# Six store slots for shared rows, and an earlier register load on TensorE ahead of the expert loop

**Trace summary.** How to read it: one execution, slowest core, us unless ns; L and a number is a source line. 1 busy time by engine, 2 the same in 40 slices (tenths; PEclk the granted TensorE clock), 3 DMA queues, 4 the chain that set the end, 5 groups by cost and what they waited for, 6 DMA issues and landing times.

```text
span 527.3 us, 9612 instructions
## 1 busy us (share of the span) xinstructions
PE 459.4 (87%) x1994; PEld 318.9 (60%) x1995; DVE 228.0 (43%) x981; ACT 176.5 (33%) x429; POOL 289.7 (55%) x258
## 2 busy tenths in 40 slices
PE   4899879798799999599999999999999999998500
PEld 4355756447546655367777777777777777776300
DVE  1934687727877462023333333333333333333102
ACT  2232231221221312124444444444444444443200
POOL 1500811476877777736565565566656565655520
PEclk9999897899898999989999999999999999999955
DMA  8999511133448899737666766766676756566388
GB/s 282 343 333 370 182 42 40 64 124 125 168 127 270 278 293 352 285 99 125 109 106 106 112 108 98 121 107 111 110 113 106 98 93 106 95 107 81 49 235 244
DMA packets 86193, 83.25 MB, mean 158 GB/s; under 512 B 22329, under 2 KB 80155, under 8 KB 86172
## 3 DMA queue, kind: packets, MB, share of 16 engines
q1 hardware_dynamic: 63708, 50.49, 33.2%
q0 software_dynamic: 20160, 30.43, 31.3%
q10 hardware_dynamic: 2304, 2.10, 1.2%
HBM read 43.13 MB, written 40.90 MB: 159 GB/s over the span
## 4 chain that ended last, share of the span: by engine, by line
PE 80%; DMA 7%; DVE 5%; issue 3%; ACT 2%; POOL 1%; SPq 0%; ACTq 0%; POOLq 0%
PE bank L1483 23%; PE bank L1498 17%; PE bank L1400 8%; PE bank L1300 6%; PE bank L1476 5%; PE bank L1491 4%; PE bank L1411 4%; PE bank L1286 3%; DMA gate_up<-token_sums 3%; DMA token_sums<-tok_buf,dest 2%; PE bank L1202 2%; PE bank L1373 2%; DMA XH<-in_L_attn_x 1%; PE bank L1234 1%; PE bank L1338 1%
## 5 line engine op out<-in xcount | busy, mean ns | idle before, releaser
L607 POOL DMA_INDIRECT token_sums<-tok_buf,dest x104 | 161.5, 1553 | 110.7 <-ACT tok_buf L797 36.5
L1483 PE MATMUL bank<-gate_up,tok_buf 128*128 x416 | 142.3, 465 | 0.4 <-DVE tok_buf L1149 0.4
L1149 DVE COPY tok_buf<-bank 128x256 f32<-128x256 f32 x104 | 44.1, 424 | 180.8 <-PE bank L1476 180.8
L577 POOL DMA_INDIRECT pair_rows<-XH,rows_i x96 | 96.6, 1007 | 44.3 <-issue 28.4
L1498 PE MATMUL bank<-down,tok_buf 88*128 x416 | 109.1, 385 | 0.0
L1483 PEld LDWEIGHTS bank<-gate_up,tok_buf 128*128 128x128 f32 x416 | 79.8, 192 | 29.3 <-issue 2.1
L1498 PEld LDWEIGHTS bank<-down,tok_buf 88*128 88x128 f32 x416 | 70.6, 190 | 7.7 <-issue 0.2
L797 ACT ACTIVATE tok_buf<-bank,tok_buf 128x256 f32<-128x256 f32 x104 | 49.3, 474 | 53.2 <-PE bank L1498 52.0
L782 ACT ACTIVATE tok_buf<-bank 128x176 f32<-128x176 f32 x104 | 33.0, 318 | 81.2 <-PE bank L1483 81.2
L1476 PEld LDWEIGHTS bank<-ident,tok_buf 128*128 128x128 f32 x208 | 27.5, 142 | 41.1 <-issue 32.6
L1476 PE MATMUL bank<-ident,tok_buf 128*128 128x128 f32 x208 | 41.3, 281 | 9.0 <-issue 8.2
(11 more groups left out here) (164 smaller groups left out, 438.2 us busy)
## 6 DMA issues: line engine op xcount, KB each, us to landing
tok_buf<-pair_rows SPq DMA_DIRECT2D x104, 128.0 KB, 2.5
gate_up<-in_L_ffn_gate_w SPq DMA_DIRECT2D x8, 704.0 KB, 8.5
gate_up<-in_L_ffn_up_w SPq DMA_DIRECT2D x8, 704.0 KB, 8.8
down<-in_L_ffn_down_w SPq DMA_DIRECT2D x2, 2816.0 KB
pair_rows<-sh_rows SPq DMA_DIRECT2D x1, 5120.0 KB, 19.3
XH<-in_L_attn_x SPq DMA_DIRECT2D x4, 512.0 KB, 9.7
token_sums<-sh_rows ACTq DMA_DIRECT2D x16, 128.0 KB, 6.1
gate_up<-token_sums SPq DMA_DIRECT2D x4, 512.0 KB, 5.7
```

The lines of the kernel that those rows point to most:

```text
L577: nc.gpsimd.indirect_dma_start(out=pair_rows, out_offset=bass.IndirectOffsetOnAxis(ap=rows_i[:, t, k:k + 1], axis=0), in_=XH[:, t, :], in_ ...
L607: nc.gpsimd.indirect_dma_start(out=token_sums[c % 2], out_offset=bass.IndirectOffsetOnAxis(ap=dest[:, c:c + 1], axis=0), in_=yw[:, c, :], ...
L1149: V.tensor_copy(xT[:, c % 2], banks[0][:, 0:C].rearrange("p (k n) -> p k n", k=KC)).then_inc(xT_copied, 1)
L1483: last = mm(banks[1 + c % 2][:, 0:M2], xT[:, c % 2, k, :], gate_up[:, bass.ds(e * (KC * M2) + k * M2, M2)], start=k == 0, stop=k == KC - 1)
```

**Timings so far.**

- time, median of 3 runs: 528.05 us (524.68 to 528.3)
- span of the profiled execution, first to last instruction: 527.3 us
- TensorE busy: 459.4 us, 87%
- GpSimd busy: 289.7 us, 55%
- VectorE, ScalarE busy: 228.0 us (43%), 176.5 us (33%)
- granted TensorE clock, whole span: 0.944
- granted clock at 216 to 220, 220 to 224, 224 to 228 us: 1.00, 0.82, 0.50
- SyncE's first four loads of block rows: issued from 210.39 us

**Computes.**

```python
h = _layernorm(x) * (1 + ca) + sa
x = x + ga * _L0_attn_ref(h, w_qkv, w_proj, b_proj)
h = _layernorm(x) * (1 + cb) + sb
# experts, for every token:
routed = sum over its six experts e:  topk_w[e] * ((silu(h @ gate_w[e]) * (h @ up_w[e])) @ down_w[e])
shared = (silu(h @ sh_gate_w) * (h @ sh_up_w)) @ sh_down_w
x = x + gb * (routed + shared)
```

**Change tried.** Shared rows are stored from six slots: the two of `sh_rows` and four of `X`, whose tiles the first dispatch (now with a semaphore of its own) must have left. TensorE waits for the map, loads the number of turns and the first experts ahead of the last `shared_rows`, uses them for the first two blocks and the first turn, and waits for each bank at its first write in the loop, and for the weights only after it has turned two blocks. GpSimd waits for the rows of a group once per group, not at each dispatch.

```diff
-        dispatched = [sem(f"{n}_rows_dispatched") for n in ("front", "last")]
+        dispatched = [sem(f"{n}_rows_dispatched") for n in ("first", "front", "last")]
...
-        sh_stored = [sem(f"shared_rows_stored{s}") for s in range(2)]
+        SLOTS = 2 + GT
+        sh_slots = [sh_rows[:, s, :] for s in range(2)] + [X[:, t, :] for t in range(GT)]
+        sh_stored = [sem(f"shared_rows_stored{s}") for s in range(SLOTS)]
...
-        def blocks(eng, step):
+        def blocks(eng, step, last_turn=None):
-            last_turn = load_last_turn(eng)
+            if last_turn is None:
+                last_turn = load_last_turn(eng)
...
-            sp.wait_ge(dispatched[0], 16 * FRONT * TOPK)
+            sp.wait_ge(dispatched[0], 16 * GT * TOPK)
+            sp.wait_ge(dispatched[1], 16 * (FRONT - GT) * TOPK)
...
-                    pool.wait_ge(recs_ready, t // GT + 1)
+                    if t % GT == 0 and k == 0:
+                        pool.wait_ge(recs_ready, t // GT + 1)
...
-            pool.wait_ge(dispatched[1], 16 * GT * TOPK)
+            pool.wait_ge(dispatched[2], 16 * GT * TOPK)
...
-                    wait(act_e, sh_stored[t % 2], 16 * (t // 2))
-                    nc.scalar.activation(sh_rows[:, t % 2, :], ps[:, 0:C], ACT.Copy).then_inc(free(key), 1)
+                    s = t % SLOTS
+                    if t == 2:
+                        act_e.wait_ge(dispatched[0], 16 * GT * TOPK)
+                    wait(act_e, sh_stored[s], 16 * (t // SLOTS))
+                    nc.scalar.activation(sh_slots[s], ps[:, 0:C], ACT.Copy).then_inc(free(key), 1)
                     await_read(act_e, key)
-                    act_e.dma_start(sums_v[0][:, b, i, :], sh_rows[:, t % 2, :]).then_inc(sh_stored[t % 2], 16)
+                    act_e.dma_start(sums_v[0][:, b, i, :], sh_slots[s]).then_inc(sh_stored[s], 16)
...
             hidden(1, 1)
+            PE = mybir.EngineType.PE
+            drained_by(("map",))
+            last_turn = load_last_turn(pe)
+            first_experts = load_values(pe, PE, 0, 0, -1)
             shared_rows(1, 1)
-            for bank in range(8):
+            def before_the_loop(bank):
                 pe.wait_ge(drained[bank], uses[bank])
-            pe.wait_ge(ld_early, 16 * EARLY // 8 * 2 * KC)
-            pe.wait_ge(ld_late, 16 * (2 + 2 * KC))
...
             def turn_act(c, n):
+                if first(n):
+                    before_the_loop(3)
...
             def down_rows(c, n, e):
+                if isinstance(n, int) and n < 2:
+                    before_the_loop(4 + n)
...
-            experts = load_values(pe, PE, 0, 0, 0)
+            before_the_loop(0)
             for c in range(2):
                 turn_x(c, c, 0)
+            pe.wait_ge(ld_early, 16 * EARLY // 8 * 2 * KC)
+            pe.wait_ge(ld_late, 16 * (2 + 2 * KC))
             for c in range(2):
-                gate_and_up(c, c, experts[c])
+                before_the_loop(1 + c)
+                gate_and_up(c, c, first_experts[c + 1])
...
-                experts = load_values(pe, PE, 0, turn, -1)
+                experts = first_experts if first(turn) else load_values(pe, PE, 0, turn, -1)
...
-            blocks(pe, step)
+            blocks(pe, step, last_turn)
```

More of the change, by code:

```diff
@@ L575, in dispatch @@
                     t, k = n // TOPK, n % TOPK
-                    pool.wait_ge(recs_ready, t // GT + 1)
+                    if t % GT == 0 and k == 0:
+                        pool.wait_ge(recs_ready, t // GT + 1)
                     nc.gpsimd.indirect_dma_start(
                         out=pair_rows, out_offset=bass.IndirectOffsetOnAxis(ap=rows_i[:, t, k:k + 1], axis=0),
-                        in_=XH[:, t, :], in_offset=None).then_inc(dispatched[t >= FRONT], 16)
+                        in_=XH[:, t, :], in_offset=None).then_inc(dispatched[(t >= GT) + (t >= FRONT)], 16)
             second_deviation(0, 0)
@@ L595, in _ @@
                 pool.wait_ge(shares_stored[g], 16)
-            for s in range(2):
-                pool.wait_ge(sh_stored[s], 16 * (NT // 2))
+            for s in range(SLOTS):
+                pool.wait_ge(sh_stored[s], 16 * len(range(s, NT, SLOTS)))
             def scatter(c, n, turns):
@@ L1500, in down_rows @@
                 last.then_inc(y_done, 1)
-            PE = mybir.EngineType.PE
-            experts = load_values(pe, PE, 0, 0, 0)
+            before_the_loop(0)
             for c in range(2):
                 turn_x(c, c, 0)
+            pe.wait_ge(ld_early, 16 * EARLY // 8 * 2 * KC)
+            pe.wait_ge(ld_late, 16 * (2 + 2 * KC))
             for c in range(2):
-                gate_and_up(c, c, experts[c])
+                before_the_loop(1 + c)
+                gate_and_up(c, c, first_experts[c + 1])
             def step(turn, last):
-                experts = load_values(pe, PE, 0, turn, -1)
+                experts = first_experts if first(turn) else load_values(pe, PE, 0, turn, -1)
                 for c in range(R):
```

**Outcome.** Run time went down by 1.0%.

The changed kernel takes 522.48 us (median of 10 runs, 519.96 to 525.44), the kernel before in the same session 528.62 us (10 runs, 524.68 to 530.65). The ratio is 0.9899, 95% interval 0.9875 to 0.9923: 1.0% faster, 6.1 us by the medians. Predicted were 521.8 us, 518.0 to 526.0.

What follows compares the result with a forecast made beforehand. The loop was taken as bound by TensorE, with the change acting on the seam ahead of it. Gains of 4.7 + 1.8 + 0.5 = 7.0 us, less 0.8 for GpSimd, gave 521.8 us, likely between 518.0 and 526.0.

Steps and rivals of the forecast that it cites:

- the last 3.32 us of the idle stretch: TensorE's gap ahead of the loop: issue time after ScalarE ended at 220.02 us, read as register loads, mostly hidden once moved.
- about 1 us of the idle stretch would stay: TensorE's gap ahead of the loop: of 5.73 us, 4.7 go and about 1 stays, as the first rows must land.
- ScalarE's copies would end about 1.9 us earlier: Shared rows ahead of the loop: with six slots ScalarE's row copies keep up with the matmuls, ending about 1.9 us earlier.
- The clock's share: Loop start on TensorE: at full clock about 1.8 us return on eight gate and up matmuls, some 0.5 on transposes.
- 7.0 were counted: Seam ahead of the loop: 4.7 us of idle time plus 1.8 and 0.5 us from the clock, 7.0 us in sum.
- 6.2 were forecast: Whole kernel: the seam's 7.0 us less 0.8 us for GpSimd, giving 521.8 us.
- The 0.8 us taken off for GpSimd: Loop: deduction from the 7.0 us because GpSimd's scatters gain less than 4 us at first and must catch up.
- would not come before 231 us: GpSimd at loop start: dispatch ends at about 228.15 us, so the first scatter can hardly move from 234.73 to before 231.
- the scatters must then catch up within the loop: Loop on GpSimd: gaining less than 4 us at first, at a pace of 2.51 us when DMA holds it, it must catch up.
- the way given for the other side: Loop: GpSimd never catches up, weighted rows wait for slots, 26 turns cost 0.3 us each, 529 us; slower by over 1%: 0.04.

**Why the prediction was right, and where it was not.**

The main cause of the gain is that TensorE no longer stands idle between the last shared rows and the loop: 5.73 us before, none after. With that its clock stays at full speed there, and the first transposes and the first eight gate and up matmuls take some 2.5 us less. Of the two things that made the idle stretch, ScalarE's copies waiting for store slots and TensorE's register load behind them, the load counts most by the runs. The kernel with the early loads alone (two slots, one wait for all banks) took 522.12 us, ratio 0.9882 (0.9859 to 0.9906), as much as the whole change with 522.48 us and 0.9899. With six slots and GpSimd's fewer waits, but TensorE's part as before, it took 524.51 us, 0.9943 (0.9921 to 0.9965). The two gains do not add up, and the traces do not show why: the early loads alone bring the third group of gate and up matmuls forward by 3.4 us, the slots by 2.8 us, and the whole change by 7.9. The split of the wait by banks and GpSimd's fewer waits were not timed alone.

- The prediction read the last 3.32 us of the idle stretch as register loads. That was right for the most part: one load of eight experts' numbers took 2.70 us of it, and the rest is mostly five waits that were already met. With TensorE's part left as before, 3.35 us stood in the chain of waits again; with the loads ahead of the shared rows they are gone, and the shared rows took 5.53 us as before. The early loads stand between 206.6 and 208.3 us, behind 24 queued matmuls of the hidden layer, and the shared rows (212.48 us) start as soon as these end, with no idle time between. By the Trainium skill, "Advanced Engine Details and Errata", section "Sequencer Loop", an engine's sequencer pushes engine instructions into a queue and executes control instructions itself, and other engine instructions can be read and queued meanwhile. The trace agrees that the matmuls go on through the loads.
- That these loads were only moved is not the whole of it. The load of 2.70 us was dropped, and the loads in the early place took 0.49 and 0.78 us. No run moves the long load or drops it in its old place, so how much of the 3.3 us is the place and how much the dropped load is not shown.
- That about 1 us of the idle stretch would stay, as the first rows must also land, was too careful: none did. The rows and the late weights were there; the first transpose started at 217.85 us.
- That ScalarE's copies would end about 1.9 us earlier was near: 220.01 to 218.43 us, 1.6, or 2.0 counted from the start of the shared rows. With two slots, the early loads and the split wait the kernel took 520.74 us, no more than with six, so beside the early loads the slots brought nothing that the time shows.
- The clock's share, 1.8 us on the first eight gate and up matmuls and 0.5 on the transposes, came out as 2.0 (4.67 to 2.63) and 0.5 (0.66 to 0.38 and to 0.41). It is read from two traces; two attempts to hold the clock without moving the loads, by 11 and by 44 transposes in the idle stretch, failed, so it is not isolated.
- So the seam gave 7.9 us where 7.0 were counted, and the time 6.1 where 6.2 were forecast. That the two totals agree so well is partly luck. Most of what lies between 7.9 and 6.1 is that the traces are single executions: the one of the changed kernel was 1.6 us faster than its median, and the one of the kernel before took about 0.5 us more than its median (an estimate from its span of 527.3 us and the 1.8 us by which the other executions exceed theirs).
- The 0.8 us taken off for GpSimd had a partly wrong reason. That the first scatter (GpSimd's adding of a block's rows to the sums) would not come before 231 us was right (231.06). That the scatters must then catch up within the loop did not happen: they stayed 3.9 to 5.6 us behind ScalarE's weighing, and 58.9 us of ScalarE's idle time ended with GpSimd. In the trace this slows TensorE's blocks by 0.6 us in all, where it was 0.1 before, so the size was near. With TensorE held back by 2.9 us, by 24 transposes that nothing uses, that wait is gone and the time is the same (522.17 us); in single traces the head start was worth 1.2 us at the loop's exit.
- That the lag makes every turn dearer and the kernel slower, the way given for the other side, did not happen: even with GpSimd's first scatter a further 3.8 us later, where TensorE's blocks lost 3.0 us, the kernel took 523.20 us.

One reserve remains. Two kernels that only added transposes in the idle stretch, and started the loop no earlier, ran 0.4% faster than the kernel before (525.44 and 526.90 us). Their loops were 2.7 and 2.0 us shorter than that of the kernel before, all of it at the first block of the turns, for a reason that no run here shows. In the changed kernel's trace the same blocks took 1.1 us less than before. Of the 1.0%, up to 0.4% may thus come from something other than the seam.

**What to carry to other kernels.**

Look for register loads in a stretch that the chain of waits calls "issue", and look at each load's own duration: here a wait with one load of 2.70 us stood bare for 3.3 us, and two shorter loads behind a queue of matmuls showed no idle time at all. When two edits shorten one wait, time each alone before you add their gains. And before you count a start on one engine in full, look at when its consumer can start: here the scatters came only 3.7 us earlier where TensorE came 7.9 us earlier, and 2.9 us of that head start could be given back with no change of the time that the runs resolve.

**What the hardware showed.**

A load of eight numbers into registers can cost four times as much as another one. The load of eight experts' numbers that stands right ahead of the loop took 2.62 to 2.76 us in the four kernels that have it, also where TensorE was still busy with 44 transposes when it began; the load of eight in the early place took 0.60 to 0.83 us in the other six, and most of those in the loop 0.60. The long one reads from the map's entry 1 on, the short ones from a multiple of four; SyncE's loads of eight, one past a multiple of four as well, took 1.67 to 2.74 us in the kernel before. No run tests whether that is the reason.

The granted clock fell after idle stretches of very different length, and not always after the same ones. Ahead of the loop it fell after 5.73, 4.99, 3.78, 3.18 and 2.03 us of idle time and stayed after 1.45 us; the 2.03 us, in the run with 44 transposes, were followed by one more wait of 0.61 us. At the loop's exit TensorE idles for 2.03 to 2.34 us in all ten profiled kernels; in six of them the clock fell there to half (1.2 of 2.4 GHz) and in four it stayed. These are stretches of the changed kernel, where it fell, and then of the kernel before, where it stayed after 2.06 us (granted clock third from the right):

```profile
478.00:480.00 2.00, 1.99 (x9) 1.62 (x10) 0.91 (x5) 0.58 (x2) 0.84 (x2) 0.83 0.61 69
480.00:482.00 2.00, 2.00 (x5) 1.08 (x4) 0.00 (x0) 0.28 (x1) 1.17 (x1) 0.50 0.32 29
```

```profile
486.00:488.00 2.00, 1.81 (x10) 1.57 (x11) 0.91 (x5) 0.51 (x2) 0.42 (x1) 1.00 0.64 75
488.00:490.00 2.00, 2.00 (x12) 1.55 (x11) 0.80 (x4) 1.04 (x3) 0.72 (x1) 1.00 0.11 17
```

By the starts of the weighing, the turn across the exit took 13.9 to 14.2 us where the clock fell and 12.3 us where it stayed, so about 1.7 us of the difference between two single executions can be this alone.
